# A latent-attention and expert block: turns and score rows by transfers instead of TensorE, queries rotated in PSUM

### What is the reference?

```python
h = _layernorm(x) * (1 + ca) + sa
q = rmsnorm(h @ q_a_w.T, q_a_ln) @ q_b_w.T            # 16 heads of 64 + 64 rotated
ckv = h @ kv_a_w.T
c, k_pe = ckv[..., :32], ckv[..., 32:]
kv = rmsnorm(c, kv_a_ln) @ kv_b_w.T                   # k_nope, v of every head
q_pe, k_pe = _rope(q_pe, k_pe, S)
scores = einsum(query, key) / sqrt(128)
attn = softmax(scores, axis=-1)
x = x + ga * (einsum(attn, v) @ o_w.T)
h = _layernorm(x) * (1 + cb) + sb
x = x + gb * (experts(h) + shared(h))
```

### What was edited?

- `turn` and `rows` are gone from TensorE. Instead of the turn, SyncE's queue moves the sums of a finished half-head to DRAM and back with 8 to a partition, VectorE inverts them (`invert`, at the start of group 2), two more moves spread the inverses over 32 partitions for each chunk, GpSimd multiplies (`scale`, after its step 10), and two transfers store the result in `cbar`, which now holds the heads already turned. Instead of the rows, VectorE transposes a 128x32 tile of the negated maxima in blocks (`peaks`), and four transfers put them into `qc_lo`.
- The rotation writes the products with the cosines and the sum back into the ring's bank, and `split` reads the bank; the bank is held until `qr_lo` is made.
- The ring's count of uses stays at 36 for a half-head: where `turn` and `rows` were, two banks are skipped, behind the last maximum of chunk 1 in groups 1 and 4 (`PAUSES`; such a maximum counts as two uses).
- The 129 transfers that clear `expert_rows` are spread over the half-heads, five each.
- In the expert stage TensorE's turns, ScalarE's copies and their buffers are gone; the last half-head is divided there, by VectorE in token tiles 2 and 4, and `project` of tile 8 waits for it.

```diff
-def attention(nc, hT, weff, c_hi, c_lo, cosq, sinq, keys, ident, a, routing, slots_dram, cbar):
+def send_sums(sp, k, scaling, done):
+
+    att_t, recip_wide, sums, sums_dram, recips_dram = scaling
+    for c in range(2):
+        sp.dma_start(sums_dram[k:k + 1, c * QC:(c + 1) * QC],
+                     att_t[k % 2][c * CP + C:c * CP + C + 1, :]).then_inc(done, 16)
+
+
+def fetch_sums(sp, k, scaling, done):
+
+    att_t, recip_wide, sums, sums_dram, recips_dram = scaling
+    sp.dma_start(sums[:, :], sums_dram[k:k + 1, :].rearrange("o (p j) -> (o p) j", p=P)).then_inc(done, 16)
+
+
+def send_recips(sp, k, scaling, done):
+
+    att_t, recip_wide, sums, sums_dram, recips_dram = scaling
+    sp.dma_start(recips_dram[k:k + 1, :].rearrange("o (p j) -> (o p) j", p=P), sums[:, :]).then_inc(done, 16)
+
+
+def spread_recips(sp, k, scaling, done):
+
+    att_t, recip_wide, sums, sums_dram, recips_dram = scaling
+    for c in range(2):
+        sp.dma_start(recip_wide[k % 2][c * CP:c * CP + C, :],
+                     recips_dram[k:k + 1, c * QC:(c + 1) * QC].to_broadcast([C, QC])).then_inc(done, 16)
+
+
+def send_rows(sp, peaks, qc_lo, done):
+
+    rows = qc_lo[C:C + ROPE + 1:ROPE, :].rearrange("c (j b n) -> c j b n", j=4, b=4)
+    for b in range(4):
+        sp.dma_start(rows[:, :, b, :], peaks[b * HALF:b * HALF + 8, :]).then_inc(done, 16)
+
+
+def store_heads(sp, k, scaling, cbar, done):
+
+    att_t, recip_wide, sums, sums_dram, recips_dram = scaling
+    h, half = k // 2, k % 2
+    for c in range(2):
+        at = h // 4 * S + half * 2 * QC + c * QC
+        sp.dma_start(cbar[h % 4 * C:(h % 4 + 1) * C, at:at + QC],
+                     att_t[k % 2][c * CP:c * CP + C, :]).then_inc(done, 16)
+
...
-        def plan(g, first=False, more=True, after=True):
+        def plan(g, more=True, after=True):
 
-                aside = {(1, 0): ("turn", not first), (6, 8): ("rows", more)}.get((g, len(rounds)))
-                if aside and aside[1]:
-                    now.append((aside[0], None, None, None))
...
+        PAUSES = [(1, BEGUN[g][1] - 1) for g in (1, 4)]
+        for what in PAUSES:
+            EVENTS.insert(EVENTS.index(what) + 1, "pause")
         USES = len(EVENTS)
-
-        def use_of(m, what, first=False, more=True, after=True):
+        assert USES % RING == 0
+
+        def uses_of(what):
+
+            return 2 if what in PAUSES else 1
+
+        def use_of(m, what):
 
             place = EVENTS.index(what)
-            if first and place < EVENTS.index("turn"):
-                place += 1
-            if not after and place > EVENTS.index("rope"):
-                place -= 1
-            if not more:
...
+            def clear(first, last):
+                for n in range(first, last):
+                    sp.dma_start(rows[n, :, :], zeros[:, :]).then_inc(zeroed, 16)
+
+            for m in range(2):
+                sp.wait_ge(neg_ready, m + 1)
+                send_rows(sp, peaks, qc_lo[m], rows_in)
+            for k in range(2 * H - 1):
+                sp.wait_ge(o_copied, k + 2)
+                send_sums(sp, k, scaling, moved)
+                sp.wait_ge(moved, MOVES * k + 32)
+                fetch_sums(sp, k, scaling, moved)
+                sp.wait_ge(answered, 2 * k + 1)
+                send_recips(sp, k, scaling, moved)
+                sp.wait_ge(moved, MOVES * k + 64)
+                spread_recips(sp, k, scaling, moved)
+                clear(min(5 * k, BLANKS), min(5 * k + 5, BLANKS))
+                sp.wait_ge(answered, 2 * k + 2)
+                store_heads(sp, k, scaling, cbar, stored)
+                if k + 2 < 2 * H:
+                    sp.wait_ge(neg_ready, k + 3)
+                    send_rows(sp, peaks, qc_lo[k % 2], rows_in)
+            sp.wait_ge(stored, 32 * (2 * H + 1))
+            sp.wait_ge(zeroed, 16 * (BLANKS + DK + 6))
 
...
-            with gp.Fori(0, H) as h:
+            for n in range(2):
+                gp.wait_ge(zero_rows, 3 + n)
+                gp.memset(recip_wide[n][:, :], 0.0).then_inc(zero_rows, 1)
+
+            def scale(m, half):
+
+                gp.wait_ge(moved, MOVES * m + MOVES)
+                gp.wait_ge(o_copied, m + 2)
+                gp.tensor_tensor(att_t[half][0:CP + C, :], att_t[half][0:CP + C, :], recip_wide[half][0:CP + C, :],
+                                 ALU.mult).then_inc(answered, 1)
+
+            def head(h, first=False):
                 for s in range(STEPS):
                     n = h * STEPS + s
                     gp.wait_ge(p_ready, n + 3)
                     gp.wait_ge(o_mm, n + 1)
                     gp.tensor_tensor(prob_lo[s % NB][:, :], prob[s % 2][:, :], prob_hi[s % NB][:, :],
                                      ALU.subtract).then_inc(lo_ready, 1)
+                    if s % 16 == 10 and (s > 16 or not first):
+                        scale(2 * h + s // 16 - 1, 1 - s // 16)
+
+            head(0, first=True)
+            with gp.Fori(1, H) as h:
+                head(h)
...
-                        act.wait_ge(ring_mm, use_of(2 * h, "turn")[0] + 1)
...
             act.preload_act_table(ACT.Exp)
@@ -853,25 +944,23 @@
 
                 tok = slice(half * QC, (half + 1) * QC)
                 v.wait_ge(ring_mm, use + 1)
-                step.mark(v.tensor_tensor(qr_raw[:, :], bank[:, :], cosq[:, tok], ALU.mult))
-                for n, (dst, src) in enumerate(((HALF, 0), (0, HALF), (ROPE + HALF, ROPE), (ROPE, ROPE + HALF))):
-                    turned = v.tensor_tensor(rot[dst:dst + HALF, :], bank[src:src + HALF, :], sinq[src:src + HALF, tok], ALU.mult)
-                    if n < 3:
-                        step.mark(turned)
-                turned.then_inc(ring_used, 1)
-                v.wait_ge(ring_used, use + 1 + RING)
+                for dst, src in ((HALF, 0), (0, HALF), (ROPE + HALF, ROPE), (ROPE, ROPE + HALF)):
+                    step.mark(v.tensor_tensor(rot[dst:dst + HALF, :], bank[src:src + HALF, :], sinq[src:src + HALF, tok],
+                                              ALU.mult))
                 step.settle()
-                step(v.tensor_tensor(qr_raw[:, :], qr_raw[:, :], rot[:, :], ALU.add))
-
-            def split(m, half, use, bank, first=False):
+                step(v.tensor_tensor(bank[:, :], bank[:, :], cosq[:, tok], ALU.mult))
+                step.mark(v.tensor_tensor(bank[:, :], bank[:, :], rot[:, :], ALU.add))
+
+            def split(m, half, use, bank, rope_bank, first=False):
 
                 if not first:
                     v.wait_ge(s_mm, 16 * m - 16)
-                step.mark(v.tensor_copy(qr_hi[half][:, :], qr_raw[:, :]))
+                step.settle()
+                step.mark(v.tensor_copy(qr_hi[half][:, :], rope_bank[:, :]))
                 v.wait_ge(ring_mm, use + 1)
                 v.tensor_copy(qc_hi[half][:, :], bank[:, :]).then_inc(q_ready, 1)
                 step.settle()
-                step(v.tensor_tensor(qr_lo[half][:, :], qr_raw[:, :], qr_hi[half][:, :], ALU.subtract))
+                v.tensor_tensor(qr_lo[half][:, :], rope_bank[:, :], qr_hi[half][:, :], ALU.subtract).then_inc(ring_used, 1)
                 v.wait_ge(q_ready, 2 * m + 1)
                 v.tensor_tensor(qc_lo[half][:, :], bank[:, :], qc_hi[half][:, :], ALU.subtract).then_inc(ring_used, 1)
                 v.wait_ge(ring_used, use + 1 + RING)
@@ -879,66 +968,55 @@
 
             by_tile = maxes[:, :].rearrange("p (j c k) -> p j c k", j=4, c=2)
 
-            def maximum(c, n, m, use, bank, last):
+            def maximum(c, n, m, use, bank, last, uses=1, early=False):
                 at = 8 * (n // 4) + 4 * c + n % 4
                 v.wait_ge(ring_mm, use + 1)
-                v.tensor_reduce(maxes[:, at:at + 1], bank[:, :], AX.X, ALU.max).then_inc(ring_used, 1)
-                if last:
+                best = v.tensor_reduce(maxes[:, at:at + 1], bank[:, :], AX.X, ALU.max)
+                if not last:
+                    best.then_inc(ring_used, uses)
+                else:
+                    step(best)
+                    step(v.tensor_reduce(bank[:, 0:8].rearrange("p (c j) -> p j c", c=2), by_tile, AX.X, ALU.max, negate=True))
+                    v.tensor_scalar(maxneg[:, 0:8], bank[:, 0:8], 1.0 / MAX_SCALE, None, ALU.mult).then_inc(ring_used, uses)
                     v.wait_ge(ring_used, use + 1 + RING)
-                    v.tensor_reduce(maxneg[:, :].rearrange("p (j z) -> p j z", j=4)[:, :, 0:KR:C], by_tile, AX.X, ALU.max,
-                                    negate=True).then_inc(neg_ready, 1)
-                    v.wait_ge(neg_ready, m + 1)
-
-            def rows(m, half, use, bank):
-                v.wait_ge(ring_mm, use + 1)
-                v.wait_ge(q_ready, 2 * m + 2)
-                step.mark(v.tensor_scalar(qc_lo[half][C:C + 1, :], bank[0:1, :], 1.0 / MAX_SCALE, None, ALU.mult))
-                v.tensor_scalar(qc_lo[half][ROPE + C:ROPE + C + 1, :], bank[C:C + 1, :], 1.0 / MAX_SCALE, None,
```

(137 more changed lines are left out.)

78 lines of the change are left out of this document (35 added, 43 removed).

### What does the profiler show before the change?

One profiled execution on the slowest core, in us unless ns is written; L12 is line 12 of the kernel. 1 busy time (PEld: TensorE's weight loads), 2 busy tenths in 40 slices (PEclk: granted clock), 3 DMA queues, 4 the chain that ended last, 5 costly groups with the idle time before them and its releaser, 6 DMA issues. The chain is left out here.

```text
span 2004.7 us, 44742 instructions
## 1 busy us (share of the span) xinstructions
PE 1904.4 (95%) x14050; PEld 1009.2 (50%) x14050; DVE 1354.6 (68%) x2858; ACT 1390.5 (69%) x1924; POOL 1349.5 (67%) x804
## 2 busy tenths in 40 slices
PE   8969999999999999999999999999898879999986
PEld 6723444444444444444444444444386557777765
DVE  5777777877777778777787777777075435555553
ACT  5607888888888888888888888888752245555543
POOL 2426888888888888888888888888827733333330
PEclk9969999999999999999999999999998989999998
DMA  6169990000000000000000000000013569999979
GB/s 244 48 274 406 406 362 0 0 0 0 0 0 0 0 0 0 0 0 0 0 0 0 0 0 0 0 0 1 5 55 115 202 215 346 353 335 352 336 264 293
DMA packets 87873, 231.12 MB, mean 115 GB/s; under 512 B 12048, under 2 KB 45072, under 8 KB 87696
## 3 DMA queue, kind: packets, MB, share of 16 engines
q1 hardware_dynamic: 77072, 200.32, 27.8%
q0 software_dynamic: 10752, 30.16, 3.9%
HBM read 126.33 MB, written 104.10 MB: 115 GB/s over the span
## 5 line engine op out<-in xcount | busy, mean ns | idle before, releaser
L813 POOL TENSOR_TENSOR prob_lo<-prob,prob_hi 128x1024 f16<-128x1024 f32 x512 | 1084.9, 2140 | 245.6 <-ACT prob_hi L836 245.6
L885 DVE TENSOR_REDUCE maxes<-ring 128x1 f32<-128x512 f32 x1024 | 645.1, 684 | 193.7 <-PE ring L987 185.8
L834 ACT ACTIVATE prob<-p_s,prob_scale 128x1024 f32<-128x1024 f32 x512 | 570.9, 1115 | 260.1 <-PE p_s L1021 258.6
L836 ACT ACTIVATE prob_hi<-p_s,prob_scale 128x1024 f16<-128x1024 f32 x512 | 570.9, 1115 | 0.0
L987 PE MATMUL ring<-kr_hi,qr_hi 64*128 64x512 f16 x1024 | 378.7, 384 | 13.8 <-DVE qc_hi L872 7.4
L987 PE MATMUL ring<-kc_pair,qc_hi 64*128 64x512 f16 x1024 | 374.7, 383 | 0.0
L1021 PE MATMUL p_s<-qr_lo,kr_hi 64*128 64x512 f16 x1024 | 292.8, 376 | 0.0
L1021 PE MATMUL p_s<-qr_hi,kr_lo 64*128 64x512 f16 x1024 | 282.8, 377 | 0.0
L1289 POOL DMA_INDIRECT ranked_out<-y,dest x128 | 122.7, 959 | 219.7 <-DVE y L1591 216.9
L1021 PE MATMUL p_s<-qr_hi,kr_hi 64*128 64x512 f16 x1024 | 250.1, 381 | 1.6 <-ACT prob_hi L836 1.4
L1021 PE MATMUL p_s<-qc_lo,kc_one 33*128 33x512 f16 x1024 | 247.8, 378 | 0.0
(11 more groups left out here) (253 smaller groups left out, 2593.9 us busy)
## 6 DMA issues: line engine op xcount, KB each, us to landing
w<-in_experts SPq DMA_DIRECT2D x128, 608.0 KB, 5.4
expert_rows<-zeros SPq DMA_DIRECT2D x129, 544.0 KB, 7.7
rows<-expert_rows SPq DMA_DIRECT2D x128, 136.0 KB, 4.7
got<-ranked_out SPq DMA_DIRECT2D x16, 768.0 KB, 10.4
wqb<-in_wqb SPq DMA_DIRECT2D x8, 768.0 KB, 4.8
cbar<-in_woT SPq DMA_DIRECT2D x1, 2048.0 KB, 17.6
ranked_out<-y,dest POOLq DMA_INDIRECT x128, 5.3
out<-x SPq DMA_DIRECT2D x16, 128.0 KB, 4.3
```

The lines of the kernel that those rows point to most:

```text
L813: gp.tensor_tensor(prob_lo[s % NB][:, :], prob[s % 2][:, :], prob_hi[s % NB][:, :], ALU.subtract).then_inc(lo_ready, 1)
L834: act.activation(prob[s % 2][:, :], p_s[s % 2][:, :], ACT.Exp, bias=prob_scale[:, :], scale=SCALE / W_SCALE)
L836: act.activation(prob_hi[s % NB][:, :], p_s[s % 2][:, :], ACT.Exp, bias=prob_scale[:, :], scale=SCALE / W_SCALE).then_inc(p_ready, 1)
L885: v.tensor_reduce(maxes[:, at:at + 1], bank[:, :], AX.X, ALU.max).then_inc(ring_used, 1)
```

### How long did it take before?

| | |
|---|---|
| median, lowest, highest of 3 runs | 2001.33, 1999.92, 2004.06 us |
| profiled execution, its span | 2006.61 us, 2004.7 us |
| granted TensorE clock, mean | 0.976 |
| TensorE, matmuls | 1904.4 us busy (95%) |
| VectorE, ScalarE, GpSimd | 1354.6 (68%), 1390.5 (69%), 1349.5 us (67%) busy |
| GpSimd's `prob_lo` subtraction, 128x1024, x512 | 1084.9 us, 2140 ns each |
| VectorE's maxima, 128x512, x1024 | 645.1 us, 684 ns each |
| VectorE's `qr_hi` and `qr_lo` (sources in SBUF), mean | 1067 and 1894 ns |
| VectorE's `qc_hi` and `qc_lo` (source in PSUM), mean | 692 and 691 ns |
| turns of a token tile in the expert stage | 4 matmuls, 0.60 us; the projection behind them 1.89 us |
| span of one token tile there | 2.78 us |

### What did the forecast say?

TensorE, 95% busy, was taken to bound the attention loop, about 1,300 us. Gains of 33 (turn and rows) + 8 - 5 + 8 + 2 = 46 us gave 1956 us, 8 in 10 between 1938 and 1984.

### Faster or slower?

Change in run time: -2.5%.

The changed kernel takes 1950.9 us (median of 8 runs, 1945.92 to 1952.7) against 2000.75 us (8 runs) of the kernel before: a ratio of 0.9746, 95% interval 0.9732 to 0.976, or 50 us less. The profiled executions have spans of 1953.3 and 2004.7 us; the mean granted TensorE clock is 0.976 in both.

The account below looks back on a forecast made before the run.

Parts of the forecast that it names:

- the skipped banks: Attention loop: skipped banks leave the ring one bank short twice per half-head; 5 us allowed against the gain.
- the wait at the head of a half-head: TensorE waits for VectorE's late first maxima; without row writes and with queries in PSUM most goes: 8 us gained.
- the token tiles: Expert stage: TensorE, full there too, loses 16 turns of 0.5 to 0.6 us: 8 us gained.
- the turn: Attention loop: it holds TensorE 0.59 us per half-head; taking away 31 of them gains 18 us.
- the rows: Attention loop: small matmuls between scores, about 0.46 us of TensorE with the gap ahead; taking away 32 gains 15 us.
- The two row writes: VectorE loses them, 1.4 us, which helps remove most of TensorE's wait at the head of a half-head.
- GpSimd's division: Division of 96x512, about half of a 2.1 us subtraction, falls where the projection occupies TensorE for 1.3 us: costs nothing.
- the tail: Behind the last half-head: a further 2 us gained.
- The transfers: Two chains replace the turns; rows have about 8 us, sums some 9 us for two transfers; both should be met.
- The worst case that the forecast named: Transfer hops cost 4 us or more; VectorE waits at inversion, TensorE at rows, 3 us a half-head: near 2,040 us.

### Why the prediction held, and what it had wrong

The time was forecast at 1956 us and measured at 1950.9. The direction and the size held; the split was partly wrong, and the errors nearly cancelled: 5 us that the skipped banks didn't cost, 3.9 us at the start that nobody forecast and 2 to 3 us too little for the wait at the head of a half-head, against 6 us too much for the token tiles. That the total came within 5.1 us is in part luck.

**The main cause.** A group is the scores, maxima and weighings of two key tiles; a half-head has eight, 0 to 7, and VectorE copies `p_o` at the end of each half-head. The loop over the half-heads gave 40.6 of the 51.4 us of span, 1.40 us of some 40.4 in each half-head but the last two: 0.59 in group 1 (the turn), 0.46 in group 6 (the rows), 0.17 and 0.54 in turn in group 0 (TensorE waiting for a ring bank, because VectorE was late). Two things made it. One is the four transposes of each turn, taken off TensorE: put back alone they made the loop 18.2 us longer and the kernel 17 us slower. The other is VectorE's chain from the negated maxima to `qc_lo`, cut from 11.1 to 7.6 us by rotating in PSUM: with the rotation alone put back in SBUF the loop was 26.4 us longer and the kernel 30 us slower. The second is the larger, since it carries the rows' gain too. Together they are 4 us more than the loop gained. With turn, rows, rotation and row writes all put back, the loop is 3.1 us longer than before the change, 0.1 us in each group 0: something else in the change costs that.

**The turn, forecast 18 us.** Right: TensorE's scores followed the weighing in 0.31 us instead of 0.90, and put back alone it cost 17 us, 18.2 by the loop.

**The rows, forecast 15 us.** Right in size, wrong as a gain by itself. Put back on the changed kernel they cost 12 us, 14.1 by the loop. With the queries rotated in SBUF, groups 6 and 0 together took 10.7 and 11.1 us whether TensorE made the rows or not. What TensorE saves in group 6 it then waits in group 0, since VectorE's copy of `p_o` and the first maxima of the next half-head stand behind its chain: that chain ended 11.1 us behind the negated maxima, and the last weighing 11.0 us with the rows on TensorE, 10.6 without.

**The wait at the head of a half-head, forecast 8 us.** This is the step that the forecast had wrong in its working, and not in size alone: it took the rows and this wait as two gains that add. As a wait that vanishes it measured 0.17 and 0.54 us in turn, 10 us over the 29 half-heads that have it (why two half-heads differ, no run shows). But with the rotation in SBUF and all else changed, group 0 took 5.74 and 6.14 us instead of 5.01, and the kernel 30 us more (3 to 4 us of it at the start, where the first copy came at 200.6 instead of 197.0 us). The forecast priced the rotation by the wait of the kernel before, and not by what it would be once TensorE arrived earlier.

**Why the rotation counts.** GpSimd subtracts between SBUF tiles for 84% of the time between 300 and 1350 us before the change, and for 87% after it. VectorE's operations with their sources in SBUF ended when those did. Wherever one of GpSimd's subtractions ran when the cast to `qr_hi` began, the cast ended 0.28 us behind the end of that subtraction: 1.07 us long in most half-heads of the kernel before, 2.20 in the kernel with the rotation alone put back, where it began 0.2 us behind the start of one. Where none ran it took 0.43 us. The subtraction of two SBUF tiles into `qr_lo` ended 0.55 us behind in the same way: 1.89 us long against 0.68 where none ran. With the queries in PSUM both took 0.68 to 0.69 us in every half-head, though in 31 of 32 the subtraction into `qr_lo` lay wholly inside one of GpSimd's. Of the 3.5 us that the chain got shorter, 1.5 are the cast's and 1.2 the subtraction's. No run took GpSimd's work away, so this rests on where the ends fall, in all four kernels with the old rotation. The Trainium skill, page "SBUF — State Buffer", section "SBUF: two separate sides", says that a VectorE operation with two SBUF inputs (against a GpSimd operation that reads SBUF), or in a mode that takes two ports, and a GpSimd operation lock each other out for a whole instruction. For two SBUF inputs the trace agrees, with 1.89 us against 0.68 for `qr_lo`. The cast has one SBUF input, and behaves in the same way, 2.20 us against 0.43; that it ran in such a mode no run here shows.

**The two row writes.** The forecast counted their 1.4 us as shortening the chain. They were free within what can be told: with them the old chain made the loop 27.0 us longer, without them 26.4, as the cast behind them then waited for GpSimd instead.

**The skipped banks, forecast 5 us against.** Nothing: group 4, with a bank skipped, is 4.55 us before and after, and with the turn put back and no bank skipped group 1 is longer by the turn's 0.59 us alone.

**GpSimd's division.** 1.26 us each, not the 1.07 of half a subtraction, and no cost where it was looked for: group 5, where the projection lies, is 6.30 us in both. Over the whole loop TensorE waited 5.8 us for GpSimd's subtractions instead of 4.1.

**The token tiles, forecast 8 us, and the tail, 2 us.** Their sum was too large: 6.3 us from the last copy to the expert tiles. The tail was under-sized: the first projection came 2.4 us behind the copy instead of 5.9, so 3.5. The token tiles were over-sized: from the first projection to the sixteenth they gained 1.8, and 1.0 came behind them. The steady pace fell from 2.78 to 2.35 us, but only between about half of the tiles. At others TensorE waits for VectorE's routing steps, by more than before: it stood 1.7 us for `chosen` at 1428.7, where before it waited for nothing (from 1420 to 1430 us VectorE was busy 9.03 of 10 us and TensorE 7.34). And the first three tiles gained nothing. Put back, the turns and copies cost 4.2 us by the trace, and nothing that the medians can tell. The windows of the changed kernel and of the kernel before (length, busy us and count of TensorE's matmuls, its weight loads, VectorE, ScalarE and GpSimd, then granted clock, DMA share, GB/s):

```profile
1404.00:1410.00 6.00, 5.51 (x14) 4.21 (x15) 0.66 (x3) 0.00 (x0) 1.71 (x9) 0.50 0.01 1
1448.00:1456.00 8.00, 6.31 (x22) 5.15 (x23) 1.18 (x4) 1.17 (x2) 1.72 (x9) 0.50 0.44 156
```

Around the end of the attention TensorE idles (1.25 and 1.47 us between the last weighings, 1.06 us before the next stage's first matmul in the changed kernel) and is granted 0.50, its level of 1.2 GHz, in either kernel, and 1.00 again from 1411 and 1457 us on. Before, part of that time went to turns, and six of the eight matmuls of the first projection ran in it; now all of the first and half of the second do. The first projection and the fourth start 8.2 us apart now and 8.1 before, though three turns between them are gone.

**The transfers.** As forecast, both chains of transfers, the sums to DRAM and back and the rows into `qc_lo`, were in time: TensorE waited 0.3 us in all for the rows, VectorE 3.1 us for the sums. The worst case that the forecast named, such a wait in every half-head and 2,040 us, did not come. (Its working doesn't give 2,040: 3 us in each of 31 half-heads on top of 1956 is 2,049.)

**The start, not forecast.** 3.9 us came there: the first copy is at 197.0 instead of 200.9 us. With the rotation back in SBUF alone it is at 200.6.

**Small slips in the forecast's readings.** 2001.3 less its sum of 46 us is 1955, not 1956. VectorE was idle 23% of the loop (busy 813.6 of 1050 us), not 15 to 20%.

### What carries over to other kernels?

A piece taken off the busiest engine is worth its length only while no second chain comes due at the same place; add up the other engine's chain from the event that both start at, and see which ends last after the cut, not before it. Where GpSimd works most of the time, look at VectorE's operations with SBUF sources: if one form has a minimum far below its median and ends at a fixed distance behind GpSimd's operations, it is waiting, and a source in PSUM can be the cheapest cure. And price such a cure with the rest of the change in place: here it was worth some 10 us by the waits of the old trace and 30 us in the new kernel.

### What did the runs show of the hardware?

- The same 128x512 cast from a float32 tile in SBUF to float16 took 0.43 to 2.2 us, by where it fell against GpSimd's 2.13 us subtractions: where one ran at its start, it ended 0.28 us behind that one's end. A subtraction of two SBUF tiles ended 0.55 us behind, and GpSimd's pair around it took 4.40 instead of 4.22 us. From PSUM the cast took 0.69 us every time, 0.26 more than unhindered from SBUF.
- With the rotation in SBUF, taking 1.4 us of work out of VectorE's chain (the row writes) did not shorten it at all: the cast behind them then began 1.5 us earlier against GpSimd's subtractions, and took 2.20 us instead of 0.68.
- The 129 clearing transfers of 544 KB, packed into the stretch up to 300 us or spread over 26 half-heads, left the length of a half-head alone: 40.24 and 40.6 us in turn during and after them before the change, 39.02 us during and after them behind it.
